# Routed experts in 47 sorted blocks of 128 token-expert pairs, instead of every token through every expert

**Profile.** The page is one execution under the profiler, slowest core; times in us unless marked ns, Lnnn a source line. Parts: engine busy times, 40 slices in busy tenths (PEclk is TensorE's granted clock), DMA queues, the critical chain, the costliest instruction groups (busy, mean ns, idle before and its releaser), DMA issues.

```text
span 770.4 us, 12306 instructions
## 1 busy us (share of the span) xinstructions
PE 733.2 (95%) x4036; PEld 572.4 (74%) x4036; DVE 568.5 (74%) x1222; ACT 458.4 (60%) x1022; POOL 343.4 (45%) x305
## 2 busy tenths in 40 slices
PE   7996899999989999999999999998999999999996
PEld 3443455455546888898889989987879888888986
DVE  3689999998899678847884876677665655647376
ACT  4699869777765467727763675475753433425153
POOL 1006989999779733513432443132334222313130
PEclk9998999999999999999999999999999999999999
DMA  8022433433221200000010110000318551515101
GB/s 326 17 76 80 111 111 96 127 102 108 68 88 57 81 29 29 29 28 29 29 56 0 45 37 28 22 22 27 117 32 226 143 159 48 162 50 169 48 0 55
DMA packets 25212, 59.02 MB, mean 77 GB/s; under 512 B 3616, under 2 KB 5152, under 8 KB 25040
## 3 DMA queue, kind: packets, MB, share of 16 engines
q1 hardware_dynamic: 25024, 58.21, 25.0%
q10 hardware_dynamic: 144, 0.26, 0.1%
HBM read 57.21 MB, written 1.25 MB: 76 GB/s over the span
## 4 chain that ended last, share of the span: by engine, by line
PE 52%; issue 18%; DVE 13%; POOL 11%; ACT 5%; DMA 0%; DVEq 0%; POOLq 0%; SPq 0%; ACTq 0%
PE ps L1036 11%; PE ps L1038 10%; PE ps L1037 10%; PE ps L551 8%; POOL a_p L1163 4%; POOL m_ring L408 3%; PE ps L500 3%; DVE m_ring L905 3%; POOL a_wl L1157 3%; PE ps L456 2%; PE ps L509 2%; PE ps L1226 2%; PE ps L555 2%; DVE e_aw L2080 1%; DVE e_sg L2072 1%
## 5 line engine op out<-in xcount | busy, mean ns | idle before, releaser
L1163 POOL TENSOR_TENSOR a_p<-a_p,a_rs 128x128 f32<-128x128 f32 x124 | 58.9, 507 | 166.4 <-DVE a_rs L1494 166.4
L551 PE MATMUL ps<-m_ring,ident 128*128 128x512 f32 x256 | 120.5, 598 | 5.5 <-POOL m_ring L408 5.4
L1733 POOL TENSOR_TENSOR e_wl<-raw,e_wh 128x512 fp32r<-128x512 f32 (+1 forms) x55 | 57.4, 1053 | 150.8 <-ACT e_wh L1873 78.2
L408 POOL TENSOR_TENSOR m_ring<-m_ring,m_c_sb 128x1024 f32<-128x1024 f32 x40 | 94.3, 2365 | 15.2 <-DVE m_ring L905 13.8
L400 POOL TENSOR_TENSOR m_ring<-m_du,m_b_sb 128x1024 f32<-128x1024 f32 x31 | 73.4, 2366 | 59.9 <-DVE m_ring L892 59.9
L551 PEld LDWEIGHTS ps<-m_ring,ident 128*128 128x128 f32 x256 | 46.8, 190 | 49.7 <-issue 37.0
L1383 ACT ACTIVATE a_p<-a_p,a_nmax 128x128 f32<-128x128 f32 (+1 forms) x128 | 57.0, 447 | 37.4 <-DVE a_nmax L1487 37.1
L1036 PE MATMUL ps<-a_rowsh,e_wh 128*128 128x512 f32 x200 | 78.2, 391 | 0.0
L1037 PE MATMUL ps<-a_rowsl,e_wh 128*128 128x512 f32 x200 | 77.9, 389 | 0.0
L1038 PE MATMUL ps<-a_rowsh,e_wl 128*128 128x512 f32 x200 | 77.9, 389 | 0.0
L905 DVE TENSOR_TENSOR_SCAN m_ring<-m_first,ps 128x1024 f32<-128x1024 f32 x32 | 72.8, 2276 | 6.6 <-ACT ps L754 4.4
(11 more groups left out here) (233 smaller groups left out, 2118.1 us busy)
## 6 DMA issues: line engine op xcount, KB each, us to landing
raw<-in_expert_w SPq DMA_DIRECT2D x30, 384.0 KB, 3.4
raw<-in_attn_w SPq DMA_DIRECT2D x20, 512.0 KB, 3.3
m_c_sb<-bc SPq DMA_DIRECT2D x40, 256.0 KB, 3.5
m_b_sb<-bc SPq DMA_DIRECT2D x32, 256.0 KB, 4.1
e_wb<-wt SPq DMA_DIRECT2D x18, 256.0 KB, 4.6
e_wb<-wt SPq DMA_DIRECT2D x4, 448.0 KB, 5.7
e_wb<-wt SPq DMA_DIRECT2D x4, 384.0 KB, 4.3
x<-in_x_tok SPq DMA_DIRECT2D x1, 1024.0 KB, 9.5
```

The costliest lines, as they stand in the source:

```text
L408: nc.gpsimd.tensor_tensor(split(slot(n)), split(slot(n)), c_sb[:, k % C_BUFS:k % C_BUFS + 1, :].to_broadcast([P, 2, HALF]), ALU.mult).then ...
L551: nc.tensor.matmul(ps[:, Y_BANK + c, :], ident[:, :], slot(n)[:, c * HALF:(c + 1) * HALF], start=False, stop=False, skip_group_check=True) ...
L1163: nc.gpsimd.tensor_tensor(p[:, b, cols], p[:, b, cols], rs[:, b, t:t + 1].to_broadcast([P, count]), ALU.mult).then_inc(norm_done, 1)
L1733: nc.gpsimd.tensor_tensor(w[1][:, k, cols], raw[:, k, cols], w[0][:, k, cols].bitcast(F32), ALU.subtract).then_inc(low, 1)
```

**Starting point.**

| what | value |
|---|---|
| measured time | 772.6 us, median of 3 runs (772.11 to 774.5) |
| span of the profiled execution | 770.4 us |
| TensorE busy | 733.2 us, 95% |
| VectorE, ScalarE, GpSimd busy | 568.5, 458.4, 343.4 us |
| stretch 560 to 720 us: TensorE busy per 40 us | 39.77, 39.64, 39.64, 39.64 us at granted clock 1.00 |
| stretch 765 to 770.4 us | TensorE 0.00, VectorE 2.48, ScalarE 0.41 us busy |
| bytes moved by DMA | 59.02 MB, mean 77 GB/s |
| first gate/up matmuls of the expert stage | about 549 us |

**Reference program.**

```python
x2 = rmsnorm(hid, ln2_w).reshape(-1, h)            # (1024, 256)
logits = x2 @ gate_w.T                             # (1024, 16)
probs = jax.nn.softmax(logits, axis=-1)
top_w, top_i = jax.lax.top_k(probs, 4)
top_w = top_w / jnp.sum(top_w, axis=-1, keepdims=True)
wfull = jnp.sum(jax.nn.one_hot(top_i, E, dtype=x2.dtype) * top_w[..., None], axis=1)
gu = jnp.einsum('th,eih->tei', x2, w1)             # 16 experts, I = 176
g, u = (gu[..., :I], gu[..., I:])
act = jax.nn.silu(g) * u
down = jnp.einsum('tei,ehi->teh', act, w2)
routed = jnp.einsum('te,teh->th', wfull, down)
sgu = x2 @ sh_gu_w.T                               # shared expert, width 352
sg, su = (sgu[..., :SHI], sgu[..., SHI:])
shared = jax.nn.silu(sg) * su @ sh_down_w.T
return layernorm(x + hid + (routed + shared).reshape(b, s, h))
```

**Patch.** Only the shared expert still goes through all tokens. Each token's four chosen experts give 4,096 pairs; they get a slot sorted by expert, each expert's share filled up to a whole number of blocks of 128, so that 47 blocks hold any routing. One-hot matmuls turn the slots into a list of tokens. GpSimd gathers each block's 128 rows of 272 numbers (256 of x and 16 routing weights) from DRAM by indirect DMA; TensorE turns them, multiplies by the block's expert (all 16 experts stay in SBUF, split), turns the activation, and multiplies by the down weights; ScalarE scales by the routing weight; GpSimd scatters the rows with an adding indirect DMA into one of four sums in DRAM. A block whose expert does not exist is computed too, into rows that nothing reads. The four sums are then read back and joined, one tile at a time, before the layer norm. The first sum starts as the residual.

```diff
+NB = (T * TOPK + NE * (P - 1)) // P      # 47
+ACCS = 4
+EARLY = 4
 def sync(sp):                            # attention
+        for k in range(1, ACCS):
+            sp.dma_start(keep["acc"][k].rearrange("(p a) n -> p a n", p=P), zero.to_broadcast([P, TT + 1, D])
+                         ).then_inc(keep["acc_set"], 16)
...
 def sync(sp):                            # experts
+        for k in range(ACCS):
+            sp.wait_ge(added[k], 16 * ((NB - k + ACCS - 1) // ACCS))
+        for i in range(TT):
+            for k in range(ACCS):
+                sp.dma_start(space.sums[:, k, i, :], acc[k][i * P:(i + 1) * P, :]).then_inc(sum_loads[i][0], 16)
...
 def gpsimd(pool):
+        def gather(b):
+            if b >= 3:
+                pool.wait_ge(bx_turned, X_CHUNKS + b - 2)
+                pool.wait_ge(mixed, b - 2)
+            nc.gpsimd.indirect_dma_start(xg[:, b % 3, :], None, rows_dram,
+                                         bass.IndirectOffsetOnAxis(ap=space.take[:, b:b + 1], axis=0)
+                                         ).then_inc(ld_x[b % 3], 16)
+        def scatter(b):
+            pool.wait_ge(by_done, DOWNS + b + 1)
+            if b >= ACCS:
+                after_adds(pool, b - ACCS)
+            nc.gpsimd.indirect_dma_start(acc[b % ACCS], bass.IndirectOffsetOnAxis(ap=space.put[:, b:b + 1], axis=0),
+                                         yb[:, b % 4, :], None, compute_op=ALU.add).then_inc(added[b % ACCS], 16)
...
+        for t in range(NB + 3):
+            if t + 5 < NB:
+                gather(t + 5)
+            if t >= 3:
+                scatter(t - 3)
         for i in range(TT):
+            pool.wait_ge(sum_loads[i][0], sum_loads[i][1] + 16 * ACCS)
+            nc.gpsimd.tensor_tensor(space.sums[:, 0, i, :], space.sums[:, 0, i, :], space.sums[:, 1, i, :], ALU.add
+                                    ).then_inc(joined, 1)
 def tensor(pe):
+        def gate_up_rows(b, mine):
...
+            out = ps[:, G_BANK + b % 2, 0:GU]
+            for c in range(DC):
+                high = mine[:, c * GU:(c + 1) * GU]
+                low = mine[:, EPACK + c * GU:EPACK + (c + 1) * GU]
+                mm = three_passes(nc, out, [x[:, b % 2, c, :] for x in bx], (high, low), c == 0, c == DC - 1)
+            mm.then_inc(gu_ready, 1)
+        for t in range(NB + 2):
+            if t < NB:
+                held[t] = weights_of(t)
+                gate_up_rows(t, held[t])
+            if t + 2 < NB:
+                turn_rows(t + 2)
+            if 1 <= t <= NB:
+                turn_act(t - 1)
+            if t >= 2:
+                down_rows(t - 2, held.pop(t - 2))
 def scalar(act):
+        for t in range(NB + 2):
+            if t < NB:
+                silu_rows(t)
+            if t + 2 < NB:
+                high_rows(t + 2)
+            if 1 <= t <= NB:
+                high_act(t - 1)
+            if t >= 2:
+                weigh_rows(t - 2)
+            if t + EARLY < NE:
+                expert_high(t + EARLY)
 def vector(dve):
+        for t in range(NB + 2):
+            if t < NB:
+                times_up(t)
+            if t + 2 < NB:
+                low_rows(t + 2)
+                mix_of(t + 2)
+            if 1 <= t <= NB:
+                low_act(t - 1)
+            if t + EARLY < NE:
+                expert_low(t + EARLY)
+        def add_routed(i):
+            dve.wait_ge(joined, CONSTS + i + 1)
+            for k in (0, 2, 3):
+                chain(nc.vector.tensor_tensor(hid[:, i, :], hid[:, i, :], space.sums[:, k, i, :], ALU.add))
```

More of the change, by code:

```diff
@@ L37 @@
 SH_TILES = (SHI + P - 1) // P
[L38 to L41, removed]
+RAWS = 5
 FPACK = 3 * D
+GU = 2 * EI
+EPACK = DC * GU + 2 * D
+ESLOT = 2 * EPACK
+RAW_SLOTS = 4
+NB = (T * TOPK + NE * (P - 1)) // P
+LIST = NB + NB % 2
+XROW = D + NE
+ACCS = 4
+TRASH = P
+ACC_SETS = 16 * (ACCS + 1)
+EARLY = 4
 LN_EPS, RMS_EPS = 1e-5, 1e-6
@@ L121, in __init__ @@
-            sb("gap1", [P, HALF + 2 * DC * T])
-            self.xr = sb("xr", [P, TT, D])
[L123 to L126, removed]
+            self.lg, self.ex, self.eq, self.cum, self.wf, self.rank, self.slot, self.over = (
+                sb(n, [P, TT, NE]) for n in ("lg", "ex", "eq", "cum", "wf", "rank", "slot", "over"))
+            self.top, self.slots = sb("top", [P, TT, 8]), sb("slots", [P, TT, 8])
@@ new lines, in __init__ @@
+            self.cnt, self.tot = sb("cnt", [P, TT, 1]), sb("tot", [P, TT, 1])
+            self.slot_i, self.block_i = (sb(n, [P, TT, TOPK], I32) for n in ("slot_i", "block_i"))
+            self.block, self.row = sb("block", [P, TT, TOPK]), sb("row", [P, TT, TOPK])
+            self.nb, self.incl, self.excl, self.base = (sb(n, [P, NE]) for n in ("nb", "incl", "excl", "base"))
+            sb("gap0", [P, 2096 - 8 * TT * NE - 16 * TT - 2 * TT - 4 * TT * TOPK - 4 * NE])
+            self.sh_a = split("a", [P, SH_TILES, T])
@@ new lines, in __init__, with sb @@
+            self.xr = sb("xr", [P, TT, D])
+        with ExitStack() as ctx:
+            def sb(name, shape, dt=F32):
+                return ctx.enter_context(nc.sbuf_tensor(f"x_{name}", shape, dt))
+            self.bx, self.ba = ([sb(f"{n}{part}", [P, 2, 2, P], F32R) for part in "hl"] for n in "xa")
+            self.scrap = sb("scrap", [P, 2, NE])
+            sb("gap0", [P, 2096 - 16 * P - 2 * NE])
+            self.ew = sb("w", [P, NE, ESLOT], F32R)
+        with ExitStack() as ctx:
+            sb = lambda name, shape: ctx.enter_context(nc.sbuf_tensor(f"f_{name}", shape, F32))
+            sb("gap0", [P, 2096 + 2 * SH_TILES * T + 4 * HALF])
+            self.lgT = sb("lgT", [NE, T])
@@ new lines, in __init__, with part @@
+        with ExitStack() as ctx:
+            sb = lambda name, shape: ctx.enter_context(nc.sbuf_tensor(f"g_{name}", shape, F32))
+            sb("gap0", [P, 2096])
+            self.sums = sb("sums", [P, ACCS, TT, D])
+        self.rest = rest = keep["rest"]
+        at = 0
+        def part(n):
+            nonlocal at
+            at += n
+            return rest[:, at - n:at]
+        self.row_no, self.block_no, self.token_no, self.full, self.spare = (part(n) for n in (P, LIST, TT, TT, 1))
@@ new lines, in __init__ @@
+        at = 196
+        self.below, self.ones = (rest[:, at + k * P // 2:at + (k + 1) * P // 2].bitcast(BF16) for k in range(2))
+        at += P
+        self.ln2 = rest[:, at:at + D]
+        at += D
+        self.act = rest[:, at:at + 2 * D].rearrange("p (a n) -> p a n", a=2)
+        at += 2 * D
+        self.chosen = rest[:, at:at + (TT + 1) * NE // 2].bitcast(BF16)
+        at += (TT + 1) * NE // 2
+        self.expert = rest[0:1, at:at + NB]
+        at += NB + 1
+        self.later = rest[0:1, at:at + NB]
@@ new lines, in __init__ @@
+        at += NB + 1
+        self.place = rest[0:1, at:at + NB].bitcast(I32)
+        at += NB + 1
+        self.mix = rest[:, at:at + NB]
+        at += NB + 1
+        self.take, self.put = (rest[:, at + k * (NB + 1):at + k * (NB + 1) + NB].bitcast(U32) for k in range(2))
+        assert at + 2 * (NB + 1) <= 3 * HALF
+        self.xg = keep["x1"][:].rearrange("p t d -> p (t d)")[:, 0:3 * XROW].rearrange("p (a n) -> p a n", a=3)
+        self.yb = keep["x1"][:].rearrange("p t d -> p (t d)")[:, 3 * XROW:3 * XROW + 4 * D].rearrange(
+            "p (a n) -> p a n", a=4)
@@ L1646, in expert_block @@
     wh_done, w_done = sem("wh_done"), sem("w_done")
-    dh_done, d_done = sem("dh_done"), sem("d_done")
     gh_done, gl_done = sem("gh_done"), sem("gl_done")
     lgT_ready, lgT_done, lg_ready = sem("lgT_ready"), sem("lgT_done"), sem("lg_ready")
[L1650 to L1654, removed]
+    rt, ex_done, routed = sem("rt"), sem("ex_done"), sem("routed")
@@ new lines, in expert_block, with row_of, block_of, token_of @@
+    V_PAIRS = (TT - POOL_TILES) * TOPK
+    def row_of(s):
+        return space.row[:, s // TOPK, s % TOPK:s % TOPK + 1]
+    def block_of(s):
+        return space.block[:, s // TOPK, s % TOPK:s % TOPK + 1]
+    def token_of(s):
+        return space.token_no[:, s // TOPK:s // TOPK + 1]
+    CHOSEN, WEIGHTS, SLOTS, PLACE, TAKE, PUT = range(1, 7)
+    MARKED = 2 * (TT * TOPK - V_PAIRS)
+    MINE = MARKED + 1
+    TILES = ((0, 0), (1, 0), (0, 1), (1, 1), (2, 0), (2, 1))
+    VECTOR_LOWS = 2
+    bx_turned, bx_high, bx_low, X_CHUNKS = turned, hi_done, xn_done, 2 * DC
@@ new lines, in expert_block, with expert_loaded @@
+    gu_ready, silu_done, act_done, ba_high, A_TILES = u_ready, sg_done, aw_done, ah_done, len(TILES)
+    by_ready, by_done, DOWNS = dn_ready, dn_free, TT // 2
+    joined, CONSTS = keep["consts"], 9
+    raw_loads = [16 * (NG + 1 + (j < SH_TILES)) for j in range(RAW_SLOTS)]
+    def expert_loaded(engine, e):
+        j = e % RAW_SLOTS
+        engine.wait_ge(ld_raw[j], raw_loads[j] + 16 * (e // RAW_SLOTS + 1))
+    sum_loads = ([(ld_raw[j], raw_loads[j] + 16 * NE // RAW_SLOTS) for j in range(RAW_SLOTS)]
```

(275 more changed lines are left out.)

446 lines of the change are left out of this document (242 added, 204 removed).

**Effect.** The edit cost 3.5% of the run time.

The changed kernel takes 800.12 us (median of 4 runs, 796.06 to 801.77) where the kernel before takes 772.36 us in the same session: a ratio of 1.0347, 95% interval 1.0314 to 1.038. It is slower by about 27 us. The profiled execution has a span of 794.3 us against 770.4 us before. It is the quickest of the four, which differ by up to 5.7 us, so a difference of 2 or 3 us between two traces says little by itself.

The account below looks back on a forecast made before the run. TensorE was taken to bound the stage before, and GpSimd or engine hand-offs to pace the new blocks. Start 595 + blocks 118 + last scatters 7 + joining 25 = 745 us, about 747 us measured; range 705 to 800 us.

Parts of the forecast that it names:

- TensorE bounds the stage before, and its work falls by some 94 us: Routed-expert stage, 549 to 770 us: TensorE 99% busy; 22 routed tiles costing about 183 us become 47 blocks costing 89 us.
- the 89 us that I had for the blocks' matmuls: TensorE's work in 47 blocks: 4,160 columns a block at 0.46 ns a column, 1.9 us each.
- ScalarE and VectorE do not bound the blocks: Per block, ScalarE 1.6 us and VectorE about 1.4 us, some 15 us more each early for splits; neither exceeds TensorE.
- The pace is 2.5 us a block, set by GpSimd or by hand-offs: Block loop: 2.5 us a block assumed, set by GpSimd's gather and adding scatter or engine hand-offs; no row priced these.
- the 118 us of the sum: Forecast term for the blocks, running from 595 to 713 us.
- My contrary case: GpSimd takes 1.7 us or more per indirect DMA, or adds stay unhidden: pace 3.5 us, 794 us; slower given 0.29.
- Slots, one-hot rows, list and first gather take 23 us, so blocks start at 595 us: Serial work after routing weights at 572 us: estimated 23 us, only partly covered by TensorE's shared tiles.
- Last scatters 7 us and joining 25 us: After the blocks: last scatters land in about 7 us; reading back four sums, 4 MB, joining and normalizing takes about 25.
- Break-even at 3.0 us a block: Block pace at which the changed kernel was forecast to be neither faster nor slower than the one before: 3.0 us.

**Why the prediction was wrong.**

I forecast 747 us, between 705 and 800 us, faster with a chance of 0.68; measured were 800.12 us, slower by 3.5%. The main cause is GpSimd's time to issue the two indirect DMAs of each block. The profile has the gather at 0.99 us, the adding scatter at 1.59 us and 0.30 us after each, 3.18 us together, back to back, while TensorE is busy for 31.4 of 40 us. With the scatters replaced by plain stores from SyncE, the span falls from 794.3 to 761.0 us and a block takes 2.34 us; with the scatters kept but not adding, it falls to 771.8 us and a block takes 2.57 us. The adding form of the issue, 0.60 us dearer than the plain one, is by itself about as large as the whole loss: leaving it out takes 22.5 us off the span, and the changed kernel's span is 23.9 us above that of the kernel before.

- *TensorE bounds the stage before, and its work falls by some 94 us.* The first half is right: it was 99% busy. Its busy time falls by 56 us only, and by 64 us in the run with plain stores. A block costs it 2.34 us and not 1.9, as that run shows, where it is busy for 39.91 of 40 us. I priced its columns at the rate of long matmuls. In that trace a matmul of 352 columns starts 0.16 us after the last and one of 256 columns 0.12 us, as forecast; but the two pairs of 128 x 128 transposes take 0.36 us together where I had 0.23, and where TensorE goes over to matmuls of another kind, the start of the next comes late: the six matmuls of the down product take 0.91 us for 0.70, the six of gate and up 1.06 us for 0.97. 47 x 2.34 is 110 us, 21 us more than the 89 us that I had for the blocks' matmuls.
- *ScalarE and VectorE do not bound the blocks.* Right in the steady part: from 680 to 720 us they are busy for 17.82 and 14.25 of 40 us. In the first twelve blocks, beside the split of the experts, it is open: with the stores on SyncE those blocks came about 2.98 us apart where later ones took 2.34 us, with TensorE, VectorE and ScalarE all about 80% busy.
- *The pace is 2.5 us a block, set by GpSimd or by hand-offs.* This is the step that failed most. It had no row behind it; GpSimd was named as one of two possible limits, and the size was wrong. GpSimd needs 3.18 us a block. Measured between the first gate/up matmul of a block and the last scatter's issue, a block takes 151.0 / 47 = 3.21 us, 33 us more in all than the 118 us of the sum. That the average is so near the steady 3.19 us is in part chance: the first scatter comes 13 us after the first gate/up matmul, and the last ones, with no gathers between them, are 1.86 us apart. With plain stores from SyncE the same part takes 119.3 us, so all of the 33 us hangs on GpSimd's scatter. My contrary case asked for 1.7 us or more for each indirect DMA, a pace of 3.5 us and 794 us; with the gap behind each, the two take 1.29 and 1.89 us. That the measured time came near 794 us (800.12 us, and a span of 794.3 us) is luck: the pace was lower than in that case and the start later.
- *Slots, one-hot rows, list and first gather take 23 us, so blocks start at 595 us.* They start at 611.0 us, 16 us later. The slots are known at 579.8 us. Then GpSimd makes 16 of the 64 comparisons for the one-hot rows, one by one, until 593.1 us; TensorE waits 17 us for low parts of the shared expert that stand behind them in GpSimd's order, runs half of the shared down projection, some of it at half clock, and lists the tokens only at 600.3 us. The list moved ahead of that projection brought the first gather 6.7 us forward but the span only 1.9 us.
- *Last scatters 7 us and joining 25 us.* The sum is right, 32.4 us from the issue of the last scatter to the end, but by luck: the last scatter lands after 3.8 us, and reading back, joining and normalizing take 28.6 us, so the two terms miss by 3 to 4 us in opposite directions. With two sums instead of four this part takes 24.1 us and the kernel gains about 5 us.
- *Break-even at 3.0 us a block.* It was placed with the early start. With the start at 611.0 and the tail of 32.4 us it lies at (770.4 - 32.4 - 611.0) / 47 = 2.70 us. The run without adding, at 2.73 us on average over its blocks, ends at 771.8 us, 1.4 us above the kernel before, as this would have it.

So the sum missed by 16 us at the start, 33 us in the blocks and less than 1 us at the end, 49 us of span. Even with the scatters off GpSimd, where TensorE is the limit again in the steady part, the span is only 9 us below that of the kernel before: the late start and the tail, in which TensorE has nothing to do, eat most of what the smaller work saves.

The Trainium skill's page DMA: Bandwidth & Descriptors (SWDGE vs HWDGE vs iDMA) states that adding in a DMA is tied to GpSimd's software path; no run here tries it elsewhere, but by that rule the 1.59 us could not be handed to SyncE as the plain stores were. The same page (Anatomy of one DMA) puts the fixed cost of a DMA mainly in its completion and calls the making of descriptors small. In this trace an adding scatter lands 3.8 us after its issue begins, and the issue is 1.59 us of that, which is not small; the wait for landing is hidden, with two sums too as long as gathers stand between the scatters, and what sets the pace is the 0.99 and 1.59 us of issuing 128 rows. Here the measurement decides.

**What to carry to other kernels.**

Before work is cut into blocks that are gathered and scattered, price the issuing engine per block as an engine of its own: two indirect DMAs of 128 rows, one of them adding, took 3.18 us of GpSimd with the gaps behind them, more than the 2.34 us of matmuls and transposes that they fed. More destination sums hide the landing of adds, which was not the limit here, as two sums kept the same pace as four, and each costs at the end (two of them 8.3 us); the count is to be set by the wait seen, not by caution. What must be known before the first block (sort, list, first gather) and what follows the last (read-back, join) is serial time, and belongs in the sum beside the work saved.

**What the runs showed that I had not expected.**

- Adding makes the issue of an indirect DMA dearer on GpSimd: 1.59 us against 0.99 us for 128 rows of 1 KB with the same indices; 0.30 us pass between any two of them.
- VectorE and GpSimd hold each other up. An operation of VectorE on two 128 x 128 tiles of SBUF took 2.20 us, where the same one took 0.29 us in the kernel before; it ended just after a GpSimd operation that had started earlier:

```profile
564.36 2.82 POOL L1872 TENSOR_TENSOR x_w<-raw,x_w 128x1216 fp32r<-128x1216 f32 x1 [1.25 <-ACT x_w L2120]
...
565.13 2.20 DVE L2295 TENSOR_TENSOR e_ex<-e_lg,e_top 128x128 f32<-128x128 f32 x1
```

  It goes the other way too: the gather issued at 614.21 us, while VectorE made a low part of 1,216 columns, took 2.06 us instead of 0.95. Five gathers of the changed kernel were issued while such an operation of VectorE ran; they took 1.50 to 2.12 us, and each ended 0.8 to 0.9 us after it. The Trainium skill's page SBUF — State Buffer (Who interferes with whom) states that a VectorE instruction with two SBUF inputs contends with a GpSimd instruction that reads SBUF, over ports that they share; for the operation of VectorE the trace agrees, 2.20 us against 0.29 us. Whether the gathers were held by the same ports is not shown.
- In the 17 us from 577 to 594 us, in which TensorE was idle, the mean granted clock was 0.60, and the first matmuls after them, of 256 columns, came 0.21 us apart until 597.3 us, then 0.12 us: the lower of the two levels, 1.2 instead of 2.4 GHz.
